# A DLRM tower with compressed interaction layers: fields through PSUM, picks first, cross products through ScalarE

**Profiler page.** The page is one execution under the profiler, slowest core; times in us unless marked ns, Lnnn a source line. Parts: engine busy times, 40 slices in busy tenths (PEclk is TensorE's granted clock), DMA queues, the critical chain, the costliest instruction groups (busy, mean ns, idle before and its releaser), DMA issues.

```text
span 161.4 us, 3358 instructions
## 1 busy us (share of the span) xinstructions
PE 153.0 (95%) x1324; PEld 143.0 (89%) x1324; DVE 89.0 (55%) x276; ACT 72.4 (45%) x162; POOL 93.1 (58%) x95
## 2 busy tenths in 40 slices
PE   6779999899999999699999999999999999999994
PEld 5669986359999999589999999999999999999992
DVE  5994378997988999992069069002934920000000
ACT  3557522333368927023579003357900345790022
POOL 4778777787878777787777778777772000000000
PEclk9999999999999999999999999999999999999999
DMA  5969311001001111000111100110110000000000
GB/s 115 393 118 266 87 14 14 10 8 19 11 12 16 14 14 16 12 12 12 17 12 12 16 12 12 15 14 12 12 16 8 0 4 0 0 4 0 0 0 1
DMA packets 6362, 5.38 MB, mean 33 GB/s; under 512 B 3398, under 2 KB 5818, under 8 KB 6220
## 3 DMA queue, kind: packets, MB, share of 16 engines
q1 hardware_dynamic: 3532, 3.74, 7.8%
q0 software_dynamic: 2816, 1.45, 7.0%
HBM read 5.18 MB, written 0.00 MB: 32 GB/s over the span
## 4 chain that ended last, share of the span: by engine, by line
PE 73%; DVE 21%; issue 2%; DMA 1%; ACT 0%; DVEq 0%
PE ring_ps L820 29%; PE z_ps L847 19%; PE h_ps L889 5%; DVE stack L687 5%; DVE coef L660 4%; PE h_ps L901 3%; DVE mom L508 3%; PE ring_ps L733 3%; PE h_ps L884 3%; DVE feat L604 3%; PE z_ps L764 2%; PE h_ps L749 2%; DVE diag L590 2%; DVE feat L565 2%; PE ring_ps L798 1%
## 5 line engine op out<-in xcount | busy, mean ns | idle before, releaser
L329 POOL DMA_INDIRECT rows_sb<-in_tbl_dram,ids_sb x88 | 92.3, 1048 | 28.1 <-issue 26.5
L820 PE MATMUL ring_ps<-diag,feat 128*109 128x108 f32 x512 | 51.6, 260 | 1.7 <-DVE diag L590 1.7
L820 PEld LDWEIGHTS ring_ps<-diag,feat 128*109 128x109 f32 x512 | 50.4, 176 | 2.5 <-issue 2.5
L604 DVE TENSOR_TENSOR feat<-feat 128x728 f32<-128x728 f32 x32 | 28.3, 911 | 0.4
L346 ACT COPY mom<-ring_ps 109x448 f32<-109x448 f32 x32 | 17.0, 532 | 22.4 <-PE ring_ps L820 22.2
L847 PE MATMUL z_ps<-mom,coef_x 91*128 91x128 f32 x208 | 23.9, 276 | 0.0
L565 DVE STREAM_TRANSPOSE feat<-rows_sb 128x416 f32<-128x416 f32 (+2 forms) x12 | 7.3, 643 | 29.8 <-DMA rows_sb<-in_tbl_dram,ids_sb 29.7
L847 PEld LDWEIGHTS z_ps<-mom,coef_x 91*128 91x128 f32 x208 | 23.5, 192 | 0.0
L590 DVE TENSOR_TENSOR diag<-feat,mask 128x416 f32<-128x416 f32 x32 | 17.8, 587 | 0.1
L347 ACT COPY mom<-ring_ps 64x416 f32<-64x416 f32 x32 | 15.9, 498 | 0.2
L369 ACT ACTIVATE z_sb<-z_ps,bias_z 128x128 f32<-128x128 f32 x8 | 2.9, 367 | 25.5 <-PE z_ps L847 25.4
(11 more groups left out here) (104 smaller groups left out, 146.4 us busy)
## 6 DMA issues: line engine op xcount, KB each, us to landing
feat<-in_L_rec_W_dram SPq DMA_DIRECT2D x1, 1664.0 KB, 6.9
rows_sb<-in_tbl_dram,ids_sb POOLq DMA_INDIRECT x88, 2.4
wt<-in_W_top_dram SPq DMA_DIRECT2D x2, 512.0 KB
diag<-in_tbl_dram SPq DMA_DIRECT2D x4, 125.0 KB
w_sb<-in_L_rec_W_dram SPq DMA_DIRECT2D x1, 338.0 KB
ids_sb<-in_ids_dram SPq DMA_DIRECT2D x1, 52.0 KB, 2.2
bias_in<-in_L_rec_b_dram SPq DMA_DIRECT2D x2, 0.5 KB
dense_sb<-in_dense_ctx_dram SPq DMA_DIRECT2D x1, 32.0 KB, 10.0
```

The costliest lines, as they stand in the source:

```text
L329: nc.gpsimd.indirect_dma_start(rows_sb[:, t, f * K:(f + 1) * K], None, tables[f], bass.IndirectOffsetOnAxis(ap=ids_sb[:, t, f:f + 1], axis ...
L604: nc.vector.tensor_tensor(dst, one.unsqueeze(2).to_broadcast([P, CHUNK, ND, C]), two, ALU.mult).then_inc(s_pairs[c], 1)
L820: last = nc.tensor.matmul(into[0:ROWS, b, 0:COLS * QUADS], feat[:, t % 2, c, s, 0:ROWS], diag[:, t % 2, s].rearrange("p l q -> p (l q)"), ...
```

**Timings so far.**

| what | before |
|---|---|
| median of 3 runs | 163.6 us (163.4 to 164.24) |
| the profiled execution | 163.24 us, span 161.4 us |
| TensorE matmul busy | 153.0 us (95%) |
| VectorE busy | 89.0 us (55%) |
| ScalarE busy | 72.4 us (45%) |
| GpSimd busy | 93.1 us (58%) |
| granted TensorE clock | 1.00 over the span |

**Reference program.**

```python
e = jnp.stack([tbl_0[ids[:, 0]], ..., tbl_25[ids[:, 25]]], axis=1)     # (512, 26, 32)
x1 = jnp.einsum('bik,bjk,hij->bhk', e, e, W1) + b1[None, :, None]      # 128 rows
x2 = jnp.einsum('bik,bjk,hij->bhk', x1, e, W2) + b2[None, :, None]     # 128 rows
z = jnp.sum(jnp.concatenate([x1, x2], axis=1), axis=-1)                # (512, 256)
h = jnp.concatenate([z, dense_ctx], axis=1)
h = jnp.maximum(h @ W_top1 + b_top1, 0.0)
h = jnp.maximum(h @ W_top2 + b_top2, 0.0)
y = h @ W_top3
```

**Change tried.**

- VectorE transposes the fields of a clique into a PSUM bank (`fields_ps`), field after field. A copy puts them into `feat`, and the diagonal and one operand of the pair products come from the bank. The bank is one of the two that held `z_ps`, whose parts share the other one.
- The loads of W2 and W1 are issued by ScalarE's queue, and those of the four small tables stand behind the ids on SyncE's. The small tables are picked ahead of the turning of W2, with the choices placed among VectorE's work on W1; five memsets are placed behind the comparisons.
- ScalarE copies the cross products out of PSUM to SBUF (`copy_other`), and VectorE adds each half of them in two instructions (`add_others`) in place of 38 that read PSUM.
- The turns of the first clique's weights move into the moments of the first tile.

The core of the diff:

```diff
+        sums = sb("sums", [P, 2 * C * P])
+        stack = sums[:, 0:C * P].rearrange("h (l c r) -> h l c r", l=C, c=2)
+        coef_s = sums[:, C * P:2 * C * P].rearrange("r (l h) -> r l h", l=C)
...
+        OTHERS = C + WRAP
+        others = [ap[:, 0:OTHERS * CROSS].rearrange("h (f u l) -> h f u l", f=OTHERS, u=C)
+                  for ap in (startup[:, 0:H1 * FIELDS], sums[:, :])]
...
-        z_ps = [bank(f"z{n + 1}_ps") for n in range(2)]
+        z_ps = bank("z_ps")
+
+        fields_ps = bank("fields_ps")
+        fields = fields_ps[:, 0:C * BL].rearrange("p (f b) -> p f b", f=C)
...
+        def z_at(t, n):
+            if t == LAST and n == 0:
+                return ring[2][:, 0:P]
+            return z_ps[:, n * P:(n + 1) * P]
+
+        def y_at(t):
+            return h_ps[1][0:1, 2 * P:3 * P] if t < LAST else ring[3][0:1, 0:P]
...
-        spare = [*h_ps, *z_ps]
-        turn_ps = [*ring[2:4], *ring] + [*h_ps, *ring[0:2]] + [*ring[2:4], *h_ps, ring[0]]
+        early_ps = [z_ps, fields_ps, *h_ps]
+        turn_ps = ring[2:4] + [*h_ps, z_ps, h_ps[0]] + [h_ps[1], h_ps[0], *ring[0:2]] + [*ring[2:4], *h_ps, ring[0]]
...
-                sp.dma_start(w2_nat, w2).then_inc(s_w2, 16)
-                sp.dma_start(w1_sb[:, :, :], w1).then_inc(s_w1, 16)
+                for j, f in enumerate(HOT):
+                    sp.dma_start(tab[0:TP, j, :], tables[f].rearrange("(p w) k -> p (w k)", p=TP)).then_inc(s_tab, 16)
...
+            act.dma_start(w2_nat, w2).then_inc(s_w2, 16)
+            act.dma_start(w1_sb[:, :, :], w1).then_inc(s_w1, 16)
...
+            def copy_other(n):
+
+                c, a = divmod(other_banks[n][0], C)
+                cnt = len(other_banks[n])
+                act.wait_ge(s_other_pe, n + 1)
+                last = nc.scalar.copy(others[c][:, a:a + cnt].rearrange("h f u l -> h (f u l)"),
+                                      h_ps[n % 2][:, 0:cnt * CROSS])
+                again = min(cnt, WRAP - a)
+                if again > 0:
+                    last = nc.scalar.copy(others[c][:, C + a:C + a + again].rearrange("h f u l -> h (f u l)"),
+                                          h_ps[n % 2][:, 0:again * CROSS])
+                last.then_inc(s_other, 1)
...
-            for n in range(BANKS_W2T):
-                f0, f1 = n * PER_BANK, min((n + 1) * PER_BANK, FIELDS)
-                act.wait_ge(s_w2T_pe, n + 1)
-                nc.scalar.copy(w2T[:, f0:f1, :].rearrange("m l h -> m (l h)"),
-                               ring[n % 4][:, 0:(f1 - f0) * P]).then_inc(s_w2T, 1)
+                nc.scalar.copy(low[:, j, :], early_ps[j][:, :]).then_inc(s_low, 1)
+            copy_picked(0)
+            copy_picked(1)
+            copy_picked(2)
+            copy_w2T(0)
+            copy_w2T(1)
+            copy_picked(3)
+            for n in range(2, BANKS_W2T):
+                copy_w2T(n)
...
+            for n in range(OTHER_HALF):
+                copy_other(n)
...
+                    if t == 0 and n == CHUNKS - 1:
+                        copy_turned(FIRST, EARLY - 1)
+                    if t == 0 and n == CHUNKS + 1:
+                        copy_turned(EARLY - 1, EARLY)
...
-            nc.vector.memset(cross_l[:, :, :], 0.0)
-            nc.vector.memset(bsum[:, :], 0.0)
-            nc.vector.memset(mom_l[:, :, :], 0.0)
-            nc.vector.memset(denseT[:, :, :], 1.0)
-            nc.vector.memset(feat[:, 0, :, :, PAIRS:LIN], 0.0).then_inc(s_gap, 1)
...
+            choose(0)
...
+            choose(1)
...
+            nc.vector.memset(cross_l[:, :, :], 0.0)
+            nc.vector.memset(bsum[:, :], 0.0)
+            nc.vector.memset(mom_l[:, :, :], 0.0)
+            nc.vector.memset(denseT[:, :, :], 1.0)
+            nc.vector.memset(feat[:, 0, :, :, PAIRS:LIN], 0.0).then_inc(s_gap, 1)
+            choose(2)
...
+            choose(3)
...
+                if t == 0 and c == 0:
+
+                    dve.wait_ge(s_w2T, BANKS_W2T)
...
+                    dve.wait_ge(s_diag[1 - c], CHUNKS * (t + c))
+                    dve.wait_ge(s_pairs[1 - c], CHUNKS * (t + c))
                 dve.wait_ge(s_rows[t][c], 16 * GOT[c])
                 for f0, f1 in RUNS[c]:
-                    last = nc.vector.transpose(feat[:, t % 2, c, :, LIN + f0:LIN + f1].rearrange("p b f -> p f b"),
+                    last = nc.vector.transpose(fields_ps[:, f0 * BL:f1 * BL],
                                                rows_sb[:, t, (c * C + f0) * K:(c * C + f1) * K])
                 last.then_inc(s_fieldsT, 1)
-
-            def picked_of(t):
-
-                if t == 0:
-                    dve.wait_ge(s_picked, NH)
-                for j in range(0, NH, 2):
-                    i0, i1 = HOT[j] - C, HOT[j + 1] - C
-                    last = nc.vector.tensor_copy(feat[:, t % 2, 1, :, LIN + i0:LIN + i1 + 1:i1 - i0],
-                                                 picked[:, j:j + 2, t, :].rearrange("p j b -> p b j"))
-                last.then_inc(s_fieldsT, 1)
+                if c == 1:
+                    if t == 0:
+                        dve.wait_ge(s_picked, NH)
+                    for j in range(0, NH, 2):
+                        i0, i1 = HOT[j] - C, HOT[j + 1] - C
+                        last = nc.vector.tensor_copy(fields[:, i0:i1 + 1:i1 - i0, :], picked[:, j:j + 2, t, :])
+                    last.then_inc(s_fieldsT, 1)
+                dve.wait_ge(s_fieldsT, 3 * t + 1 + 2 * c)
+                nc.vector.tensor_copy(feat[:, t % 2, c, :, LIN:ROWS], fields.rearrange("p f b -> p b f"))
...
-                                      feat[:, t % 2, c, :, LIN:LIN + WRAP]).then_inc(s_wrap, 1)
+                                      fields[:, 0:WRAP, :].rearrange("p f b -> p b f")).then_inc(s_wrap, 1)
...
-                    feat[:, t % 2, c, bs, LIN:ROWS].unsqueeze(3).to_broadcast([P, CHUNK, C, QUADS]),
+                    fields[:, :, bs].rearrange("p f b -> p b f").unsqueeze(3).to_broadcast([P, CHUNK, C, QUADS]),
...
-                one = feat[:, t % 2, c, bs, LIN:ROWS]
-                two = bass.AP(one.tensor, one.offset, [list(one.ap[0]), [RS, CHUNK], [1, ND], [1, C]])
+                one = fields[:, :, bs].rearrange("p f b -> p b f")
+                at = feat[:, t % 2, c, bs, LIN:ROWS]
+                two = bass.AP(at.tensor, at.offset, [list(at.ap[0]), [RS, CHUNK], [1, ND], [1, C]])
...
-                    if t == 0:
-                        choose(g)
+                if t == 0:
+                    add_others(0)
...
+                    if t == 0 and g == 1:
+                        add_others(1)
+
+            def add_others(c):
+
+                dve.wait_ge(s_own, OWN_HALF * (1 + c))
+                dve.wait_ge(s_other, OTHER_HALF * (1 + c))
+                table = coef[:, (1 - c) * C, c * PAIRS:]
+
+                def rows(d, cnt):
+                    at = table[:, d * C:]
+                    return bass.AP(at.tensor, at.offset, [list(at.ap[0]), [C, cnt], [1, C], [CW, C]])
+
+                def found(f, u, step, cnt):
+                    at = others[c][:, f, u, :]
+                    return bass.AP(at.tensor, at.offset, [list(at.ap[0]), [step, cnt], [CROSS, C], [1, C]])
+
+
+                nc.vector.tensor_tensor(rows(0, ND), rows(0, ND), found(0, WRAP, C, ND), ALU.add).then_inc(s_sums, 1)
+                dve.wait_ge(s_sums, 2 * c + 1)
+                nc.vector.tensor_tensor(rows(1, ND - 1), rows(1, ND - 1), found(1, WRAP - 1, CROSS - C, ND - 1),
+                                        ALU.add).then_inc(s_sums, 1)
...
+            def turn_w2(n):
+
+                if n == 0:
+                    pe.wait_ge(s_w2, 16)
                 if n < 4:
-                    pe.wait_ge(s_hot, n + 1)
+                    pe.wait_ge(s_low, n + 1)
...
+                    pe.wait_ge(s_picked, n + 1)
+                if n == 0:
+                    pe.wait_ge(s_w1s, 2)
...
-                    pe.wait_ge(s_hot, NH)
-                    pe.wait_ge(s_low, 2)
-                if j >= 2:
-                    pe.wait_ge(s_picked, j - 1)
+                pe.wait_ge(s_hot, j + 1)
...
+                    if t == 0 and n == CHUNKS - 1:
+                        turn(FIRST, EARLY - 1)
                     if t == 0 and n == CHUNKS + 1:
-                        other(len(other_banks) - 1)
+                        turn(EARLY - 1, EARLY)
...
-            for n in range(OWN_HALF):
-                own(n)
-            for k in range(OWN_HALF):
-                own(OWN_HALF + k)
-                if k < OTHER_HALF:
-                    other(k)
             group_rows(0)
             group_rows(1)
-            turn(0, 1)
             pick_rows(0)
-            turn(1, 2)
             group_rows(2)
             pick_rows(1)
-            turn(2, 3)
             group_rows(3)
-            turn(3, 4)
             pick_rows(2)
-            turn(4, EARLY)
+            turn_w2(0)
+            turn_w2(1)
             pick_rows(3)
-            for n in range(OTHER_HALF, len(other_banks) - 1):
```

(141 more changed lines are left out.)

20 lines of the change are left out of this document (4 added, 16 removed).

**Estimate beforehand.** TensorE, hardly resting, was taken as the bound; only the start and its 1.7 us wait could give time. Moments 1.4 us earlier and the second tile near 67 instead of 68.8 us left 1 to 2 us gain: 162.3 us, between 159.8 and 166.5.

**Effect.** The edit cost 3.7% of the run time.

The changed kernel takes 169.84 us (169.04 to 170.26 in 4 runs) against 163.77 us: 1.0374 times as long, with a 95% interval from 1.0347 to 1.0401.

What follows compares the result with a forecast made beforehand.

Steps and rivals of the forecast that it cites:

- The comparisons begin about 2 us earlier: At the start on VectorE: the comparisons, which took 5.14 us, begin about 2 us earlier, without the memsets ahead of them.
- the first table product at 20 us: At the start on TensorE: with the small tables picked first, the first table product comes at 20 us instead of 12.8.
- The stretch behind the first product: TensorE's table work shrinks from 28.1 to about 17 us, ready at 37 us; moments start at 39.5 us, after VectorE's additions.
- The two additions: VectorE adds first cross products before the second clique: 1,183 and 1,014 elements at 2.4 ns each, about 4.7 us.
- the second tile was put at 67 us: Early turns of some 1.3 us interrupt the moments, the fold ends about 2 us earlier; second tile near 67 instead of 68.8 us.
- TensorE's wait of 1.7 us for the second tile: TensorE's one wait, 1.7 us for VectorE's second tile, is removed by the earlier end of the fold.
- The way to a slower kernel that was named: VectorE's multiply reads strided PSUM at 2 ns per element: 1.5 us, not 911 ns; second tile near 72, kernel 167 us; slower 0.28.

**Why the prediction was wrong.**

It forecast 162.3 us, between 159.8 and 166.5, and faster with a chance of 0.56; the change made the kernel slower, 169.84 us against 163.77. **The main cause is a load:** with W2 and W1 issued by ScalarE's queue, the ids, issued at the same moment on SyncE's, landed at 9.21 us instead of 2.90, and both the picks and the gathers begin with them. The kernel before with those two loads alone moved to ScalarE's queue took 169.4 us against 163.2, as much longer as with the whole change. That the two losses are so alike is in part chance, for the changed kernel had a second fault, a wait behind which the clock fell, and a shorter stretch of table work against it.

Point by point:

- **"The comparisons begin about 2 us earlier" and "the first table product at 20 us" failed.** They took the landing of the ids from the kernel before, where W2 stood behind them in the same queue. The comparisons began 4.9 us later (10.51 against 5.66 us), and the first product at 26.82 us. These 6.8 us are most of the 9.1 us by which the second tile was later than forecast. Counted from the landing of the ids the step was right: the comparisons began 1.3 us behind it instead of 2.8, and the first product 17.6 us behind it, which with the ids at 2.90 us would have been 20.5 us, an estimate.
- **The picks need a second load early, the four tables, and that had no term in the sum.** They were used near 30 us before. With the changed kernel's W2 and W1 held until the ids had landed, the ids came at 2.77 us and the tables at 16.04 us, and the kernel got no faster. With all of it in one queue behind the ids the tables came at 10.05 us (167.45 us), and with W1 and W2 held until they had landed, at 8.82 us (1.0089 times the kernel before). In no run did the picks' products begin before 8.8 us; the tables are slow even with nothing but the gathers beside them, which took 14.6% of the DMA engines' time there. In that last run the first product began at 23.65 us; less the 1.39 us that VectorE waited for the tables' products and the 1.59 us for the biases, about 20.7 us is a second estimate for a start with every load in time. That was not run.
- **The stretch behind the first product was right in its sum:** 17 us of work and 2.5 us of waiting were forecast from there to the first moments, 17.8 and 2.1 us measured. The two additions, put at 4.7 us, took 2.37 and 2.06 us, about 2.0 ns per element. That the wait came out so near is in part luck: VectorE's wait of 5.8 us for ScalarE's copies, which came ahead of the additions, had no term.
- **What TensorE's wait for these additions would bring was not seen.** TensorE stood from 44.6 to 46.7 us for VectorE, which had itself waited 5.8 us for ScalarE's copies and then added for 4.4 us before the diagonal that TensorE needed. In the profiled execution the clock then fell to 0.50, and 64 matmuls took 7.98 us instead of 6.13. From the first moments to the second tile 29.4 us passed, not 27.5: the other 1.9 us of the error. With the loads in one queue and the additions behind the diagonal no such wait came, and 27.5 us passed, as forecast. Of four executions of the changed kernel two show a mean clock of 1.00 (169.04 and 169.53 us) and two, the profiled one among them, of 0.99 (170.16 and 170.26), so not every execution lost that much to the clock. Between two kernels that both load W2 and W1 behind the ids, the one with the additions behind the diagonal had no such wait, and a span of 168.4 us against 170.7.
- **The sum closes:** the second tile was put at 67 us. With 6.8 us for the first product, 0.4 for the stretch to the moments (19.9 instead of 19.5 us) and 1.9 for the clock, 67 + 6.8 + 0.4 + 1.9 = 76.1, and it began at 76.07 us.
- **TensorE's wait of 1.7 us for the second tile went, as forecast**, but by then everything was later.
- **The way to a slower kernel that was named did not happen:** the multiply with an operand in a strided PSUM bank was put at 1.5 us, by 2 ns per element, and takes 908 ns, 911 before. (The sum itself had counted the strided additions at 2.4 ns.) The kernel is slower by another way.

Both faults together account for the loss: with the loads in one queue and the additions behind the diagonal, the kernel took 163.6 us, 1.0022 times the kernel before (0.9987 to 1.0057). How the 6 us divide is less sharp, for the two are not independent. By the loads alone the loss fell by 2.4 us with one queue, in which the tables then held TensorE, and from 1.0374 to 1.0089 times the kernel before, some 4.7 us, with W1 and W2 also held until the tables had landed. Moving the additions on top of the one queue gave 3.85 us by the medians. What stays of the rest of the change is then no gain: the stretch from the first product to the moments, 17.8 us instead of 28.1, is paid for by the later start, 24.08 us instead of 12.83. By the start of 20.7 us estimated above, 17.8 us to the moments and 27.5 from there, the second tile would begin at 66.0 us against 68.82, so the new order could be worth some 2.8 us once the tables are in time. That is an estimate, and no run shows it.

The Trainium skill, in DMA: Bandwidth & Descriptors, section Queues, rings and completion order, says that SyncE and ScalarE each own one ring on each of the same 16 DMA engines, and that an engine takes packets from the rings that have work in turn. The trace agrees: from 3 to 7 us the changed kernel's engines took 151 packets of W2 and W1 (1.51 MB) and 151 of the ids (0.02 MB), and the 52 KB of ids took 8.47 us, not 2.16, and landed after W1's load. The same page of the Trainium skill, in the section Why a DMA increments its semaphore by 16 and not by 1, says that a load is split over the largest number of engines, up to 16, that divides the outermost dimension on both sides. For a table laid over 125 partitions that would be 5 engines, an estimate by that page. The trace agrees in size: while the tables were alone with the gathers, their queue took 32.1% of the time of 16 engines, where five of sixteen would be 31%. Which engines these were no trace here shows, and tables laid out in another way were not run.

**What to carry to other kernels.**

Before a load gets a queue of its own, look for what else is on the DMA engines in that stretch and which small load the first instructions wait for: here the second queue's large packets took turns with the small ones of the first, and the small early load paid 6 us. When work is moved to the start, its operands' landing must be a term of the sum; that a load was never waited for in the profile says nothing of how early it could have landed. Put an engine's wait for a long chain (copy out, then add) behind the work that the busiest engine needs next.

**What the runs showed of the hardware.**

- Two queues shared the DMA engines packet by packet, not byte by byte: with W2 and W1 on ScalarE's queue and the ids on SyncE's, 151 packets were taken from each from 3 to 7 us, 1.51 MB of the one and 0.02 MB of the other.
- Landing was not in the order of issue: in the changed kernel with all loads in SyncE's queue, W1's 338 KB, issued at 2.81 us, landed about 7.2 us into the span, and the last of the four tables of 125 KB, issued from 1.23 to 2.4 us in the same queue, at 10.05 us.
- The clock did not follow the length of a standstill alone. TensorE stood for 2.1 us ahead of the moments of the changed kernel, and the clock fell to 0.50 about a microsecond after it went on; with W2 and W1 held until the ids had landed it stood for the same 2.1 us at the same place, and the clock stayed at 1.00; with W1 and W2 held until the tables had landed it stood for 1.9 us at the start and the clock stayed at 1.00; in the changed kernel it stood for 6.2 us until 9.78 us, after only eight matmuls, and the records show 1.00 before and after.
- A float32 transpose of 416 elements took 620 ns into consecutive words of PSUM, 1,024 ns into the strided SBUF layout; adds whose inner step is 183 words took about 2.0 ns per element, the products with consecutive words in the output 1.2 ns (908 ns for 728).
